# One core: a gated graph network's sums in two float32r parts, with the edge counts widened in a ring

### Which function is being tuned?

```python
def step(h, Wl):
    m = h @ Wl
    agg = jax.ops.segment_sum(m[src], dst, num_segments=n)
    gi = agg @ w_ih.T + b_ih
    gh = h @ w_hh.T + b_hh
    ir, iz, in_ = jnp.split(gi, 3, axis=-1)
    hr, hz, hn = jnp.split(gh, 3, axis=-1)
    r = jax.nn.sigmoid(ir + hr)
    z = jax.nn.sigmoid(iz + hz)
    ng = jnp.tanh(in_ + r * hn)
    h_new = (1.0 - z) * ng + z * h
    return (h_new, None)
h, _ = jax.lax.scan(step, h, W)
```

### What was edited?

The state is split into two parts of type float32r instead of three of bf16, and there is one set of parts instead of two. The counts are copied from float16 to float32r by VectorE, five tiles of nodes at a time, into a ring of three groups, from which TensorE streams them. The transposes for the next layer are made in the last sums of a layer, each after the tiles whose parts it replaces, and the last ones in the gates of the last chunk and in the first sums of the next layer. The gates of a chunk come after the widenings in VectorE's program.

```diff
@@ -76,6 +77,13 @@
 NGC = 8
 GCN_TILES = (1, 3, 3, 3, 3, 4, 4, 4)
 GC = 4 * P
+GG = 5
+GW = GG * W
+NGG = NT // GG
+GR = 3
+TURNS = tuple((t, t + 1) for t in range(0, 20, 2)) + ((20,), (21, 22), (23, 24))
+EARLY = 9
+NTURN = len(TURNS)
 assert REAL % EG == 0 and REAL % 4 == 0 and ER * EPR == ET * P and REAL - KP < STEPS - KP < REAL
 assert ND >= N and BP > BSTEPS and NMC * MC == ND and 2 * HALF == BP
 
@@ -2339,8 +2347,9 @@
             e.dma_start(x1t[:, 0:ND], away[1, :, 0:ND]).then_inc(ahead, 16)
         loop = ExitStack()
         brz = self.sb("brz", [P, 6], F32, loop)
-        parts = [self.sb(f"parts{b}", [P, NT, 3, 2, P], BF16, loop) for b in range(2)]
+        parts = self.sb("parts", [P, NT, 2, 2, P], F32R, loop)
         cols = self.sb("gate_adj", [P, 2, MC // W, ROW], F16, loop)
+        stream = self.sb("gate_stream", [P, GR, MC // W, GW], F32R, loop)
         folded = self.sb("folded", [P, 2, 3 * S2], F32, loop)
         work = self.sb("gate_work", [P, 8 * MC], F32, loop)
         h = work[:, 0:NP].rearrange("p (t w) -> p t w", w=D)
...
@@ -2368,17 +2376,15 @@
             mid = half_way(lo, hi) * P
             with lane.together():
                 lane.op("v", lambda e, live=live, mid=mid: e.tensor_copy(state[:, 0, live.start:mid], flat[:, live.start:mid]))
-                lane.op("a", lambda e, at=at: e.copy(parts[0][:, at, 0, 0, :], h[:, at, :]))
+                lane.op("a", lambda e, at=at: e.copy(parts[:, at, 0, 0, :], h[:, at, :]))
                 lane.op("a", lambda e, live=live, mid=mid: e.copy(state[:, 0, mid:live.stop], flat[:, mid:live.stop]))
-            lane.op("v", lambda e, at=at: e.tensor_tensor(h[:, at, :], h[:, at, :], parts[0][:, at, 0, 0, :], ALU.subtract))
-            lane.op("a", lambda e, at=at: e.copy(parts[0][:, at, 1, 0, :], h[:, at, :]))
             with lane.together():
                 lane.dma("s", away[1, :, live], state[:, 0, live])
-                lane.op("v", lambda e, at=at: e.tensor_tensor(parts[0][:, at, 2, 0, :], h[:, at, :], parts[0][:, at, 1, 0, :],
+                lane.op("v", lambda e, at=at: e.tensor_tensor(parts[:, at, 1, 0, :], h[:, at, :], parts[:, at, 0, 0, :],
                                                               ALU.subtract))
         self.run_lanes(c)
         first.close()
-        self.gated_steps(ps, state, parts, brz, cols, folded, work, load_dense)
+        self.gated_steps(ps, state, parts, brz, cols, stream, folded, work, load_dense)
         loop.close()
         self.gated_stack.close()
         self.edge_places()
...
@@ -2661,10 +2667,9 @@
         d = work[:, 6 * most:8 * most].rearrange("p (f n) -> p f n", f=2)
         flat_x = self.x[:].rearrange("p t w -> p (t w)")
         sums = flat_x[:, 0:4 * most].rearrange("p (b f n) -> p b f n", b=2, f=2)
-        left = flat_x[:, 4 * most:4 * most + 1024].rearrange("p (b n) -> p b n", b=2)
-        agg, summed, made, reset, update, tanhs, steps, turned, part, spare, weights = (
+        widened, streamed, summed, made, reset, update, tanhs, steps, turned, high, low, weights = (
             nc.alloc_semaphore("gates_" + w) for w in (
-                "agg", "summed", "made", "reset", "update", "tanh", "steps", "turned", "part", "left", "weights"))
+                "widened", "streamed", "summed", "made", "reset", "update", "tanh", "steps", "turned", "high", "low", "weights"))
         loaded = [nc.alloc_semaphore(f"gates_loaded{b}") for b in range(2)]
         last = LAYERS * NGC
 
...
 
         with nc.Block() as block:
             @block.sync
             def _(e):
                 for i in range(2, last):
                     lo, hi = span(i)
-                    e.wait_ge(agg, i - 1)
+                    e.wait_ge(widened, NGG * (i - 1))
                     e.dma_start(cols[:, i % 2, 0:(hi - lo) // W, :], self.adj[:, lo // W:hi // W, :]).then_inc(loaded[i % 2], 16)
-                    if i % NGC == 0:
-                        e.wait_ge(made, 8 * i)
+                    if i >= NGC and i % NGC == 1:
+                        e.wait_ge(made, 8 * (i - 1))
                         e.dma_start(folded[:].rearrange("p m w -> p (m w)"), self.folded_rows[i // NGC]).then_inc(weights, 16)
                     if i == last - NGC + 2:
                         load_dense(e)
 
             @block.tensor
             def _(e):
-                def turn(i):
-
-                    two = tiles(i)
-                    for b, own in enumerate((two[0:2], two[2:])):
-                        e.wait_ge(steps, 10 * i + 10)
-                        if i:
-                            e.wait_ge(spare, 4 * (i - 1) + b + 1)
-                        for q, (t, p) in enumerate(own):
-                            for f in range(2):
-                                mm = e.transpose(ps[0:p, 6 + b, (2 * q + f) * P:(2 * q + f + 1) * P],
-                                                 state[:, f, t * P:t * P + p], self.ident[:])
-                        mm.then_inc(turned, 1)
+                def turn(layer, k):
+
+                    n = NTURN * layer + k
+                    e.wait_ge(steps, 10 * (NGC * layer + min(NGC - 1, TURNS[k][-1] // GT)) + 10)
+                    if n >= 2:
+                        e.wait_ge(low, n - 1)
+                    for q, t in enumerate(TURNS[k]):
+                        p = rows_of(t)
+                        for f in range(2):
+                            mm = e.transpose(ps[0:p, 6 + n % 2, (2 * q + f) * P:(2 * q + f + 1) * P],
+                                             state[:, f, t * P:t * P + p], self.ident[:])
+                    mm.then_inc(turned, 1)
 
@@ -2720,6 +2727,9 @@
                         e.wait_ge(weights, 16 * (i // NGC))
                     e.wait_ge(summed, i + 1)
                     for f in range(2):
+                        if f and i % NGC == NGC - 1 and i < last - 1:
+                            turn(i // NGC, EARLY)
+                            turn(i // NGC, EARLY + 1)
                         r, hn, z = (slice(g * S2 + f * P, g * S2 + (f + 1) * P) for g in (0, 2, 1))
                         count = 2 * i + f
                         e.wait_ge(reset, count)
@@ -2752,27 +2762,28 @@
                 for i in range(last):
                     lo, hi = span(i)
                     layer, c = divmod(i, NGC)
-                    now = parts[layer % 2]
-                    if i >= 2:
-                        e.wait_ge(loaded[i % 2], 16 * (i // 2))
                     e.wait_ge(summed, i)
                     if layer and c == 0:
-                        e.wait_ge(spare, 4 * (i - 3) + 4)
+                        e.wait_ge(low, NTURN * (layer - 1) + EARLY)
                     for t in range(NT):
-                        if t == 18 and layer < LAYERS - 1 and c >= 2:
-                            turn(i - 2)
-                        if t == 18 and layer and c == 0:
-                            turn(i - 2)
-                            turn(i - 1)
-                            e.wait_ge(spare, 4 * (i - 2) + 4)
-                        if t == 21 and layer and c == 0:
-                            e.wait_ge(spare, 4 * (i - 1) + 4)
-                        for m in range(3):
+                        if t % GG == 0:
+                            e.wait_ge(widened, NGG * i + t // GG + 1)
+                        if c == NGC - 1 and layer < LAYERS - 1 and t >= 2 and t % 2 == 0 and t // 2 <= EARLY:
+                            turn(layer, t // 2 - 1)
+                        if layer and c == 0 and t == 8:
+                            turn(layer - 1, EARLY + 2)
+                            turn(layer - 1, EARLY + 3)
+                        if layer and c == 0 and t == TURNS[EARLY][0]:
+                            e.wait_ge(low, NTURN * (layer - 1) + EARLY + 2)
+                        if layer and c == 0 and t == TURNS[EARLY + 2][0]:
+                            e.wait_ge(low, NTURN * layer)
+                        for m in range(2):
                             for f in range(halves(i)):
-                                mm = e.matmul(ps[:, f, 0:hi - lo], now[:, t, m, f, :],
-                                              cols[:, i % 2, 0:(hi - lo) // W, t * W:(t + 1) * W],
-                                              start=t == 0 and m == 0, stop=t == NT - 1 and m == 2)
-                    mm.then_inc(agg, 1)
+                                mm = e.matmul(ps[:, f, 0:hi - lo], parts[:, t, m, f, :],
+                                              stream[:, (NGG * i + t // GG) % GR, 0:windows(i), t % GG * W:(t % GG + 1) * W],
+                                              start=t == 0 and m == 0, stop=t == NT - 1 and m == 1)
+                        if t % GG == GG - 1:
+                            mm.then_inc(streamed, 1)
                     if c:
                         gates(i - 1)
                     if c == NGC - 1:
...
@@ -2783,16 +2794,29 @@
                 def keep(i):
 
                     lo, hi = span(i)
-                    e.wait_ge(agg, i + 1)
```

(116 more changed lines are left out.)

### What did one profiled run look like?

The page is one execution under the profiler, slowest core; times in us unless marked ns, Lnnn a source line. Parts: engine busy times, 40 slices in busy tenths (PEclk is TensorE's granted clock), DMA queues, the critical chain, the costliest instruction groups (busy, mean ns, idle before and its releaser), DMA issues. The chain is left out here.

```text
span 3733.1 us, 47560 instructions
## 1 busy us (share of the span) xinstructions
PE 3156.7 (85%) x16776; PEld 2062.1 (55%) x16776; DVE 1751.5 (47%) x4238; ACT 1460.9 (39%) x2790; POOL 480.4 (13%) x500
## 2 busy tenths in 40 slices
PE   5887979899996999999999999999984455336998
PEld 3454555577774555655665565555553344335675
DVE  8977243999977231111111111111153443356995
ACT  4666023699996221111111111101132323432797
POOL 4000000000000000000000000000007777770000
PEclk9999989899997999999999999999985555555899
DMA  5444524110102222111210221112024222111200
GB/s 162 139 163 135 224 93 167 46 63 36 40 1 94 112 116 80 53 58 62 80 58 27 88 80 58 72 66 84 1 66 131 45 53 45 30 29 71 118 32 18
DMA packets 109852, 288.67 MB, mean 77 GB/s; under 512 B 24444, under 2 KB 83423, under 8 KB 100303
## 3 DMA queue, kind: packets, MB, share of 16 engines
q1 hardware_dynamic: 93510, 263.50, 19.0%
q0 software_dynamic: 16112, 22.15, 3.1%
HBM read 233.10 MB, written 52.48 MB: 76 GB/s over the span
## 5 line engine op out<-in xcount | busy, mean ns | idle before, releaser
L2772 PE MATMUL psum<-gate_adj,parts 128*128 128x384 f16 (+1 forms) x5400 | 909.0, 330 | 17.3 <-PEq L138 10.3
L2772 PEld LDWEIGHTS psum<-gate_adj,parts 128*128 128x128 bf16 x5400 | 528.3, 98 | 392.9 <-issue 27.5
L2129 PE MATMUL psum<-gat_h,gat_pair 128*128 128x129 f32 (+1 forms) x3750 | 570.7, 291 | 9.9 <-DVE gat_pair L1933 9.0
L2129 PEld LDWEIGHTS psum<-gat_h,gat_pair 128*128 128x128 f32 (+1 forms) x3750 | 460.7, 190 | 125.1 <-issue 77.7
L1461 POOL DMA_INDIRECT edge_rows<-edge_table,src_idx x440 | 429.8, 977 | 180.3 <-issue 133.9
L2848 DVE SCALAR_TENSOR_TENSOR gate_work<-psum,bhh,gate_work 128x384 f32<-128x384 f32 (+1 forms) x80 | 50.1, 626 | 696.9 <-PE psum L2735 664.7
L1933 DVE SCALAR_TENSOR_TENSOR gat_pair<-gat_above,gat_adj 128x512 f32<-128x512 f32 (+3 forms) x525 | 326.4, 622 | 86.7 <-PE psum L2129 57.1
L2042 ACT ACTIVATE gat_above<-psum,gat_as 128x512 f32<-128x512 f32 (+3 forms) x525 | 329.7, 628 | 41.1 <-PE psum L2117 39.5
L2033 ACT ACTIVATE psum<-gat_ad_rows,gat_as 128x512 f32<-128x512 f32 (+3 forms) x525 | 334.9, 638 | 16.9
L1888 DVE SCALAR_TENSOR_TENSOR gat_acc<-gat_adj,gat_q,gat_acc 128x512 f32<-128x512 f16 (+3 forms) x497 | 328.3, 677 | 0.0
L1698 PE MATMUL psum<-edge_rows,edge_hot 128*128 128x81 f32 x826 | 179.6, 418 | 85.8 <-DVE edge_rows L1597 85.8
(11 more groups left out here) (489 smaller groups left out, 3741.0 us busy)
## 6 DMA issues: line engine op xcount, KB each, us to landing
gate_adj<-adj SPq DMA_DIRECT2D x35, 2400.0 KB, 8.2
adj<-count_stage SPq DMA_DIRECT2D x403, 100.0 KB, 1.7
gat_adj<-adj SPq DMA_DIRECT2D x8, 3200.0 KB, 10.9
gcn_adj<-adj SPq DMA_DIRECT2D x8, 2400.0 KB, 8.2
edge_place<-row_scratch SPq DMA_DIRECT2D x40, 352.0 KB, 3.6
gate_adj<-adj SPq DMA_DIRECT2D x5, 2800.0 KB, 8.9
gcn_adj<-adj SPq DMA_DIRECT2D x4, 3200.0 KB, 10.2
edge_rows<-edge_table,src_idx POOLq DMA_INDIRECT x440, 2.5
```

The source lines that it names most:

```text
L2129: mm = e.matmul(ps[0:p, b, a:a + D + 1], pair[:, g % 2, i * P:i * P + p], h1[:, hi, h, :], start=hi == 0 and i % 3 == 0, stop=hi == NT - 1 ...
L2772: mm = e.matmul(ps[:, f, 0:hi - lo], now[:, t, m, f, :], cols[:, i % 2, 0:(hi - lo) // W, t * W:(t + 1) * W], start=t == 0 and m == 0, sto ...
```

### How long did it take before?

| | before |
|---|---|
| time, median of 3 | 3739.52 us |
| span of the profiled execution | 3733.1 us |
| TensorE busy | 3156.7 us (85%) |
| VectorE busy | 1751.5 us (47%) |
| ScalarE busy | 1460.9 us (39%) |
| sums of the gated layers (L2772), busy | 909.0 us, 5400 products |
| mean granted TensorE clock | 0.887 |

### Did it help?

Faster: a run takes 6.9% less time than it did.

The changed kernel takes 3480.77 us (median of 4 runs, 3478.27 to 3484.09) against 3737.15 us for the kernel before beside it: a ratio of 0.9312, 95% interval 0.9299 to 0.9325, or 256 us less. The prediction was 3468 us.

What follows compares the result with a forecast made beforehand. The prediction took TensorE to bound the gated layers: 299 us for the sums left out, minus 22 us of waits, made 277 us less, less a little for a longer float32r period, so 3468 us, range 3435 to 3545.

Steps and rivals of the forecast that it cites:

- 299 us: Gated layers on TensorE: 50 fewer sums a step save 266 us in four layers and 33 us in layer 0.
- The condition: TensorE's sums: the saving holds only if a float32r product streams its columns at the bf16 rate.
- two passes at 322 ns a sum: TensorE's sums: float32r passes twice over its columns, 7.75 us more a step, near 4020 us; chance of slower 0.11.
- a pace of 190 ns a sum: TensorE's sums: each takes the 190 ns of a float32 load's record, about 3560 us; no chance of its own.
- Less a little for a float32r period a few ns longer: TensorE's sums: a small unsized deduction from the 277 us gain, for a float32r period a few ns longer.
- a float32 weight load to be hidden: TensorE's sums: a float32 weight load, bounded at about 120 ns, hides behind the 163 ns of a sum.
- 22 us were taken off for waits on VectorE: Gated layers: TensorE waits 10 us in layer 0 and 12 us at layer ends, with widenings of at most 2.2 us.
- a few us at the entry: Entry of the gated stage: splitting in two instead of three saves mostly hidden work, a few us.

### Why was the prediction right, and what was off in it?

The main cause of the gain is the third of the sums that is no longer made. TensorE was the limit in the gated stage, so every sum left out counts in full. The prediction priced this at 299 us from the 162 to 163 ns of a bf16 sum. With the third part's sums left out of the kernel before, and nothing else touched, the time fell by 298.1 us, to 3437.6 us. That term was exact.

The condition, that a float32r product makes one pass over its columns as a bf16 product does, held in the main: 173.4 ns for 384 columns. The two ways to a slower kernel did not happen: neither two passes at 322 ns a sum (some 4020 us) nor a pace of 190 ns a sum, set by the weight load (3560 us).

Two smaller terms were mis-sized, with opposite signs:

- "Less a little for a float32r period a few ns longer" stood for some 5 us. It is 10.9 ns a sum in the steady steps of 384 columns and 14.0 ns in the wide chunks of 448; for 3,150 sums of the one kind and 450 of the other that is 41 us. With bf16 in the place of float32r and all else as changed, the kernel took 3436.0 us for 3480.8: in all, float32r costs 45 us. It is not VectorE's traffic (with only one in 24 of the counts copied in the chunks of 384 columns: 3481.8 us), not the layout of the counts (in one piece: 3481.6 us), and not the loading of weights (with half of them loaded the sum took 172.5 ns). The loss grows with the columns, from 8 ns a sum at 256 to 14 ns at 448, so it is no fixed time of each sum. The prediction took a float32 weight load to be hidden because six transposes with their loads took 120 ns each; for 384 columns this was right, and the loss came from somewhere else.
- 22 us were taken off for waits on VectorE, 10 in layer 0 and 12 at the ends of layers, from 2.2 us for a widening of 1,920 elements, worked out from the two-input instructions' 1.05 ns an element. The widening takes 1.16 us, 0.6 ns an element. In layer 0 no wait for the ring of widened counts was left after the first group: a step takes 16.45 us, and just as long with almost no widening. At the ends of layers TensorE waited 7.4 us for the split (the cutting of the new state into the parts of the next layer), but the kernel before had waited 7.3 us there (5.1 and 2.2 us), so that the waits came to nothing as a loss. Made twice, so that it cost 2.3 us, the widening brought the time up by 27 us, to 3507.8 us, in the places that the prediction named: 13.3 us in layer 0 and 14.4 us at the ends of layers. The rows had shown only two-input instructions, and they bounded a one-input copy too high. The Trainium skill ("VectorE: DVE Perf Modes", "The perf-mode tier table") gives a copy of float32 in SBUF twice the rate of a two-input operation, 1227 against 2293 ns for 2,048 elements. The copies here change the type, which the table does not list; still, the 1160 ns for 1,920 elements of float32r agree with its float32 copy. The same table of the Trainium skill gives a bf16 copy four times the rate, 693 ns for 2,048 elements, and the 659 ns that 1,920 elements took from float16 to bf16 agree with it.

The last term, "a few us at the entry" from splitting in two, was not seen: the first sum began at 1215.16 us, and at 1215.11 before. The splitting ended 4.3 us earlier, but the first sum now had to wait for the first widening. In the other runs' traces it began between 1213.9 and 1217.5 us, so one or two us can't be read there.

The order of the work is a term that the prediction did not price. With two float16 parts, one set and the transposes in the last sums, the kernel took 3428.4 us, 9 us under the old order with two parts summed, whose splitting of the third part was still made. The traces put nearly all of it where one layer passes into the next: there TensorE waited 10.0 us (5.1 and 4.9) in the old order and 1.2 us in the new one. How much of that is the order and how much the missing third split, these two runs don't tell.

Put together from the traces: 1,575 sums of 384 columns and 225 of 448 that are no longer made, at 162.5 and 189 ns, are 298 us; the longer period of those that are left takes back 41; the waits are as long as before. That is 257 us; the stage became 256.2 us shorter. The two misses of the prediction nearly balanced, some 36 us too little for the period against 22 too much for waits, and so the forecast came within 13 us. That it came so near was in part luck: with the first miss alone it would have been 35 us too low, with the second alone 23 us too high.

What stays open is why a float32r column takes 7% longer, 0.447 ns from 256 to 448 columns against 0.415 for bf16, which is 11 ns more a sum at 384. Something also holds a float32r sum at 111.6 ns when it has only 192 or 224 columns. No run here tells what either comes from.

### What carries over to other kernels?

Where TensorE is the limit, count the products and price them at their period, from start to start in a steady step, and not by the mean duration of their records, which overlap; a third of them left out was worth its full 298 us. A new type's period has to be measured in a steady step: 11 ns more a sum, over 3,600 sums, were 41 us. Before values are split into wider parts, ask whether two float16 parts, scaled by a power of two, hold enough bits: here they needed no widened copy of the counts, streamed at the bf16 rate, and took 3428 us against 3481. And price a copy from a copy: a two-input instruction's time is an upper bound that can be twice too high.

### What was unexpected of the hardware?

- A float32r sum of 128x128 weights took 111.6 ns at 192 and at 224 columns, 117.3 at 256, 146.0 at 320, 173.4 at 384 and 203.1 at 448, where bf16 took 82.8 at 192, 95.8 at 224, 162.5 at 384 and 189.1 at 448. The type costs some 7% at full width and is dear below 256 columns.
- Halving the weights cut the weight load's record from 189 to 135 ns and left the sum as it was (172.5 ns).
- The widening took 1180 ns in the mean with its output in one piece and with its output in pieces of 16 elements, and TensorE's sum 173.4 ns in the mean with counts in pieces of 16 and in one piece of 384; only its single periods scatter less in one piece (172 to 174 ns against 169 to 181).
